# Deeper probability rings, value matmuls three steps behind, and the division by the softmax sums moved to GpSimd, in a one-core macaron block

### What is the reference?

```python
# x: (1, 2048, 128); 16 heads of 64; 2 shared and 8 routed experts, hidden size 512, float32
x = x + 0.5 * ffn(layernorm(x))
x = x + attn(layernorm(x))
x = x + 0.5 * ffn(layernorm(x))

def attn(x):
    kv = (x @ w_kv_down) @ w_kv_up
    k, v = kv[..., :1024], kv[..., 1024:]        # 16 heads of 64 each
    q = x @ w_q
    att = softmax(where(causal, einsum("bqhd,bkhd->bhqk", q, k) * 64 ** -0.5, -inf))
    return einsum("bhqk,bkhd->bqhd", att, v) @ w_out

def ffn(x):                                      # top 2 of 8 experts by x @ rW + rb
    shared = mean over 2 of gelu(x @ sW1 + sb1) @ sW2 + sb2
    moe = sum over 8 of w[:, e] * (gelu(x @ W1[e] + b1[e]) @ W2[e] + b2[e])
    return shared + moe
```

### What was edited?

The rings of probabilities grow: the full exponentials from 2 to 3 slots, the rounded ones from 4 to 6, the rests from 2 to 4. The value matmuls run 3 steps behind the scores, not 2, and the later lags move by one. The third slot of the full exponentials lies on the last quarter of the residual, which is stored to DRAM before the attention and loaded back at its end; two slots each of the other rings lie on memory of the second feed-forward layer's rest weights, which are therefore all loaded and split again for the second stage (10, not 6). `normalise` runs on POOL, in POOL's own order between the splits of keys, queries and values. The inverse sums are written to a DRAM row and broadcast from it, where they went through a row of `raw`. Two fills of constant rows on POOL move from behind the first feed-forward stage into it. The diff, without its unchanged stretches:

```diff
@@ -92,7 +92,8 @@
-    WEIGH_LAG, COPY_LAG, INVERT_LAG, NORM_LAG, PROJECT_LAG, RETURN_LAG = 2, 3, 6, 12, 14, 16
+    WEIGH_LAG, COPY_LAG, INVERT_LAG, NORM_LAG, PROJECT_LAG, RETURN_LAG = 3, 4, 7, 13, 15, 16
+    HI_RING, LO_RING, PROB_RING = 6, 4, 3
@@ -116,8 +117,8 @@
         V1 = TILES * (DH + 1)
-        W2_KEPT = ALL - 2 * V1 // HID
-        w2_lo_kept = sb("w2_lo_kept", [P, W2_KEPT, HT, P], F32R)
+        W2_OWN = ALL - 2 * V1 // HID
+        w2_lo_own = sb("w2_lo_own", [P, W2_OWN, HT, P], F32R)
         v_B = sb("v_B", [P, 2 * V1], F32R)
@@ -153,8 +154,12 @@
         MAX_AT = {"A": DH + 1, "B": 0}
-        prob_hi = w1_hi_flat[:, T:2 * T].rearrange("p (r c) -> p r c", c=BANK)
-        prob_lo = w1_hi_flat[:, 2 * T:2 * T + 2 * BANK].rearrange("p (r c) -> p r c", c=BANK)
+        w1_slots = w1_hi_flat[:, T:2 * T + 2 * BANK].rearrange("p (r c) -> p r c", c=BANK)
+        w2_slots = w2_lo_own[:].rearrange("p e h d -> p e (h d)")
+        prob_hi = [w1_slots[:, i, :] for i in range(4)] + [w2_slots[:, i, :] for i in range(2)]
+        prob_lo = [w1_slots[:, 4 + i, :] for i in range(2)] + [w2_slots[:, 2 + i, :] for i in range(2)]
         k_cross = {"A": xnT_lo, "B": sb("k_cross_B", [P, T], F32R)}
@@ -165,7 +170,7 @@
         v_stage = hbuf[:, 2:4, :].rearrange("p a (b d) -> p (a b) d", d=DH)
-        prob = hbuf[:, 0:2, :]
+        prob = [hbuf[:, i, :] for i in range(2)] + [resid[:, TILES - GQ:TILES, :].rearrange("p a c -> p (a c)")]
         oT = hbuf[:, 4:4 + GROUPS, :]
@@ -176,7 +181,6 @@
         inv_sums = sb("inv_sums", [DH, 2, BANK // DH])
-        inv_row = raw[96:97, :, :]
         inv_all = [w1_lo_flat[0:DH, ALL * HID - BANK:ALL * HID].bitcast(F32),
@@ -185,12 +189,16 @@
+        inv_row = nc.dram_tensor("inv_row", [2, BANK], F32).ap()
         w_rows = [nc.dram_tensor(f"w_rows_{f}", [E, T], F32).ap() for f in range(2)]
+        resid_rest = nc.dram_tensor("resid_rest", [P, GQ, P], F32).ap()
         def w2_lo(e):
-            if e < W2_KEPT:
-                return w2_lo_kept[:, e, :, :]
-            at = (e - W2_KEPT) * HID
+            if e < W2_OWN:
+                return w2_lo_own[:, e, :, :]
+            at = (e - W2_OWN) * HID
             return v_B[:, at:at + HID].rearrange("p (h d) -> p h d", d=P)
@@ -231,6 +239,7 @@
         w_stored = sem("w_stored")
+        resid_stored, resid_loaded = sem("resid_stored"), sem("resid_loaded")
         h_split, weighted, ffn_mm, ffn_added = sem("h_split"), sem("weighted"), sem("ffn_mm"), sem("ffn_added")
@@ -253,7 +262,7 @@
         CR_GELU, CR_Y, CR_YA, CR_HS = HT, 2, 8, 2 * HT
-        CR_ST, CR_PV, CR_O, CR_MX, CR_OP, CR_PS = 2, 4, 2, 2, 1, 2
+        CR_ST, CR_PV, CR_O, CR_MX, CR_OP, CR_PS = 2, HI_RING, 2, 2, 1, PROB_RING
         UNITS = 2 * GROUPS
@@ -281,7 +290,7 @@
             def load_w2(f, e):
-                n = e if f == 0 else ALL + e - W2_KEPT
+                n = f * ALL + e
                 if n >= 2:
@@ -344,6 +353,8 @@
             load_wpair(0)
+            sp.wait_ge(ffn_added, GROUPS)
+            sp.dma_start(resid_rest, resid[:, TILES - GQ:TILES, :]).then_inc(resid_stored, 16)
             duplicate("A", 0)
@@ -353,9 +364,10 @@
                 sp.wait_ge(inverted, unit + 1)
-                sp.dma_start(inv_row[:, u % 2, :], inv_sums[:, u % 2, :]).then_inc(inv_gathered, 16)
+                sp.dma_start(inv_row[u % 2].rearrange("(p c) -> p c", p=DH), inv_sums[:, u % 2, :])\
+                  .then_inc(inv_gathered, 16)
                 sp.wait_ge(inv_gathered, 16 * unit + 16)
-                sp.dma_start(inv_all[u % 2][:], inv_row[:, u % 2:u % 2 + 1, :].broadcast_to([1, DH, BANK]))\
+                sp.dma_start(inv_all[u % 2][:], inv_row[u % 2:u % 2 + 1, :].broadcast_to([DH, BANK]))\
                   .then_inc(inv_spread, 16)
@@ -382,6 +394,8 @@
                     sp.wait_ge(hi_ready, PIECES * 2 * PAIRS)
+                    for e in range(2):
+                        load_w2(1, e)
                     for e in range(T // HID):
@@ -392,16 +406,20 @@
             pair_body(PAIRS - 1, last=True)
+            sp.wait_ge(prob_split, 2 * NS * PAIRS + CR_PS)
+            sp.dma_start(resid[:, TILES - GQ:TILES, :], resid_rest).then_inc(resid_loaded, 16)
             spread_inverse(PAIRS, -1)
...
                 load_w1(1, e)
-            for e in range(W2_KEPT, W2_KEPT + 2):
-                load_w2(1, e)
-            store_weights(1)
-            for e in range(S, ALL):
+                load_w2(1, e - 2)
+                if e == 5:
+                    store_weights(1)
+                if e >= 5:
+                    spread_weight(1, 0, e - 3)
+            for e in range(ALL - 3, ALL):
+                if e >= ALL - 2:
+                    load_w2(1, e)
                 spread_weight(1, 0, e)
-                if S + 2 <= e < S + 4:
-                    load_w2(1, e - S - 2 + W2_KEPT + 2)
             spread_weights(1)
@@ -428,7 +446,6 @@
             def row_surroundings_A():
-                pool.wait_ge(rstd_ready, 2 * GROUPS)
                 pool.memset(k_rows["A"][DH:DH + 3, :].bitcast(F32), -1.0).then_inc(constant_parts, 1)
@@ -450,8 +467,8 @@
-            def rstd(norm):
-                for g in range(GROUPS):
+            def rstd(norm, groups=range(GROUPS)):
+                for g in groups:
                     tiles = slice(g * GQ, g * GQ + GQ)
@@ -469,7 +486,8 @@
                 pool.wait_ge(w2_loaded[e], 16 * f + 16)
-                pool.wait_ge(w2_hi_ready, e + 1)
+                if f == 0:
+                    pool.wait_ge(w2_hi_ready, e + 1)
                 pool.tensor_tensor(w2_lo(e), w2_raw(e), w2_hi[:, e, :, :].bitcast(F32),
@@ -488,9 +506,10 @@
                     lo_w1(0, e + 2)
+            pool.wait_ge(h_mm, ((GROUPS - 1) * ALL + T // HID) * HT)
+            row_surroundings_A()
             rstd(1)
             pool.wait_ge(ffn_mm, GROUPS)
-            row_surroundings_A()
             pool.memset(yT[:], 0.0).then_inc(yT_cleared, 1)
@@ -517,30 +536,53 @@
+            def normalise(p, u):
+                unit, g = UNITS * p + u, u % GROUPS
+                lo, hi = HALF["AB"[u // GROUPS % 2]]
+                pool.wait_ge(inv_spread, 16 * unit + 16)
+                if p > 0 and 0 <= u < GROUPS:
+                    pool.wait_ge(op_mm, GROUPS * (p - 1) + g + 1)
+                pool.tensor_tensor(oT[lo:hi, g, :], raw[0:DH, u % 2, :], inv_all[u % 2][:], ALU.mult)\
+                    .then_inc(normalised, 1)
+                pool.wait_ge(normalised, unit + 1 + CR_O)
             def pair_body(p, last=False):
...
                     split_v_B(p, half)
+                for u in range(-1 if p > 0 else 0, GROUPS - 1):
+                    normalise(p, u)
                 if not last:
...
                         split_lo("A", 2 * p + 2, m, p + 1)
+                for u in range(GROUPS - 1, UNITS - 1):
+                    normalise(p, u)
+                    if last and u < UNITS - 3:
+                        if u == GROUPS - 1:
+                            pool.wait_ge(pv_mm, 2 * NS * p + NS + CR_PV)
+                        for e in range(2 * (u - GROUPS + 1), 2 * (u - GROUPS + 1) + 2):
+                            split_w1(e)
+                        pool.wait_ge(w1_lo_ready, ALL + 2 * (u - GROUPS + 2))
...
             pair_body(PAIRS - 1, last=True)
-            pool.wait_ge(pv_mm, 2 * NS * (PAIRS - 1) + NS + CR_PV)
-            for e in range(T // HID):
-                split_w1(e)
-            rstd(2)
+            rstd(2, range(GROUPS - 1))
+            pool.wait_ge(rstd_ready, 3 * GROUPS - 1)
+            normalise(PAIRS, -1)
+            rstd(2, [GROUPS - 1])
             pool.wait_ge(pv_mm, 2 * NS * PAIRS + CR_PV)
+            lo_w2(1, 0)
             for e in range(T // HID, ALL):
...
                     second_choice(1)
-            for e in range(W2_KEPT, ALL):
+                lo_w2(1, e - T // HID + 1)
+            for e in range(ALL - T // HID + 1, ALL):
                 lo_w2(1, e)
@@ -647,10 +689,13 @@
                     act.wait_ge(st_mm, 2 * NS * p + n + 1)
-                    act.wait_ge(prob_split, 2 * NS * p + n - 2 + 1 + CR_PS)
-                    act.activation(prob[:, n % 2, 0:width], bank[n % 2][:, 0:width], ACT.Exp, scale=SCALE)
-                    act.wait_ge(pv_mm, 2 * NS * p + n - 4 + 1 + CR_PV)
-                    act.activation(prob_hi[:, n % 4, 0:width], bank[n % 2][:, 0:width], ACT.Exp, scale=SCALE)\
+                    if first and n == 2:
+                        act.wait_ge(resid_stored, 16)
+                        act.wait_ge(xn_ready, 2 * GROUPS)
+                    act.wait_ge(prob_split, 2 * NS * p + n - PROB_RING + 1 + CR_PS)
+                    act.activation(prob[(2 * NS * p + n) % PROB_RING][:, 0:width], bank[n % 2][:, 0:width], ACT.Exp, scale=SCALE)
+                    act.wait_ge(pv_mm, 2 * NS * p + n - HI_RING + 1 + CR_PV)
+                    act.activation(prob_hi[(2 * NS * p + n) % HI_RING][:, 0:width], bank[n % 2][:, 0:width], ACT.Exp, scale=SCALE)\
```

(30 more changed lines are left out.)

### What does the profiler show before the change?

The page is one execution under the profiler, slowest core; times in us unless marked ns, Lnnn a source line. Parts: engine busy times, 40 slices in busy tenths (PEclk is TensorE's granted clock), DMA queues, the critical chain, the costliest instruction groups (busy, mean ns, idle before and its releaser), DMA issues.

```text
span 1590.4 us, 22898 instructions
## 1 busy us (share of the span) xinstructions
PE 1487.8 (94%) x6972; PEld 1050.1 (66%) x6972; DVE 1237.5 (78%) x2221; ACT 1169.4 (74%) x2302; POOL 275.0 (17%) x233
## 2 busy tenths in 40 slices
PE   8999996899989999999999998998999986999998
PEld 6788884566656656656666665665665654788886
DVE  7977776687977887889788788797788866877776
ACT  5888883378678676786776867867777673888886
POOL 4400002432031030220211203203103021500000
PEclk8999998799999999999999999999999997999999
DMA  2411110132431432424324324243143332311111
GB/s 89 134 34 40 46 38 0 32 36 8 37 42 8 38 31 22 37 14 39 35 14 39 18 29 44 9 37 42 8 38 18 30 37 27 88 41 40 36 36 46
DMA packets 47941, 57.17 MB, mean 36 GB/s; under 512 B 14864, under 2 KB 30914, under 8 KB 45762
## 3 DMA queue, kind: packets, MB, share of 16 engines
q1 hardware_dynamic: 47840, 55.95, 26.8%
HBM read 28.94 MB, written 1.18 MB: 19 GB/s over the span
## 4 chain that ended last, share of the span: by engine, by line
PE 74%; DMA 9%; DVE 7%; issue 5%; ACT 4%; SPq 1%; POOL 0%; DVEq 0%; ACTq 0%; POOLq 0%
PE bank L1194 7%; DMA sums<-raw 7%; PE bank L1121 6%; PE bank L1171 6%; PE bank L1196 6%; PE bank L1195 6%; PE bank L1172 6%; PE bank L1031 5%; PE bank L978 5%; PE bank L1033 5%; PE bank L1032 5%; PE bank L979 5%; PE bank L980 5%; PE bank L1093 4%; PE bank L1098 2%
## 5 line engine op out<-in xcount | busy, mean ns | idle before, releaser
L651 ACT ACTIVATE hbuf<-bank 128x512 f32<-128x512 f32 (+3 forms) x640 | 342.5, 535 | 252.8 <-PE bank L1172 110.3
L904 DVE TENSOR_TENSOR w_hi<-hbuf,w_hi 128x512 fp32r<-128x512 f32 (+3 forms) x640 | 424.9, 665 | 100.2 <-ACT w_hi L653 57.5
L840 DVE TENSOR_REDUCE max_part<-bank 128x1 f32<-128x512 f32 (+3 forms) x640 | 378.5, 602 | 67.6 <-PE bank L1124 39.8
L653 ACT ACTIVATE w_hi<-bank 128x512 fp32r<-128x512 f32 (+3 forms) x640 | 340.2, 532 | 0.0
L573 ACT ACTIVATE hbuf<-bank,b1T 128x512 f32<-128x512 f32 x320 | 225.0, 703 | 57.8 <-PE bank L980 47.5
L1194 PE MATMUL bank<-w_hi,w_lo 128*65 128x512 f32 (+1 forms) x320 | 130.1, 407 | 30.9 <-DVE w_hi L904 29.3
L798 DVE TENSOR_TENSOR q_rows_B<-hbuf,q_cross_B 128x512 fp32r<-128x512 f32 x160 | 115.3, 728 | 52.3 <-ACT q_cross_B L575 51.8
L798 DVE TENSOR_TENSOR k_rows_B<-hbuf,k_cross_B 128x512 fp32r<-128x512 f32 x160 | 115.0, 729 | 44.5 <-ACT k_cross_B L575 44.4
L1121 PE MATMUL bank<-w_lo,w_hi 65*128 65x512 f32 (+2 forms) x320 | 138.9, 448 | 1.1 <-DVE max_part L840 0.5
L1171 PE MATMUL bank<-w_hi,w_lo 67*128 67x512 f32 (+1 forms) x320 | 128.0, 400 | 9.7 <-ACT w_hi L653 6.1
L1194 PE MATMUL bank<-w_hi,v_B 128*65 128x512 f32 (+1 forms) x320 | 124.7, 390 | 12.6 <-DVE w_hi L904 12.5
(11 more groups left out here) (155 smaller groups left out, 2863.6 us busy)
## 6 DMA issues: line engine op xcount, KB each, us to landing
qk_stage<-w_rows SPq DMA_DIRECT2D x64, 256.0 KB, 3.2
qk_stage<-in_L_ffn_W SPq DMA_DIRECT2D x28, 256.0 KB, 2.9
xnT_lo<-w_lo SPq DMA_DIRECT2D x8, 512.0 KB, 8.4
xnT_hi<-w_hi SPq DMA_DIRECT2D x8, 512.0 KB, 10.0
w_lo<-raw SPq DMA_DIRECT2D x32, 128.0 KB, 6.3
k_cross_B<-k_rows_B SPq DMA_DIRECT2D x8, 512.0 KB, 6.2
q_cross_B<-q_rows_B SPq DMA_DIRECT2D x8, 512.0 KB, 7.9
gate<-raw SPq DMA_DIRECT2D x32, 128.0 KB, 6.4
```

The source lines that it names most:

```text
L651: act.activation(prob[:, n % 2, 0:width], bank[n % 2][:, 0:width], ACT.Exp, scale=SCALE)
L653: act.activation(prob_hi[:, n % 4, 0:width], bank[n % 2][:, 0:width], ACT.Exp, scale=SCALE)\
L840: dve.reduce_max(max_part[:, i, part:part + 1], bank[ring[c % len(ring)]][:, 0:width], axis=AX.X)\
L904: dve.tensor_tensor(prob_lo[:, n % 2, 0:width], prob[:, n % 2, 0:width], prob_hi[:, n % 4, 0:width].bitcast(F32), ALU.subtract).then_inc(p ...
```

### How fast was the old version?

| | before |
|---|---|
| median of 3 executions | 1593.92 us (1592.99 to 1599.79) |
| profiled execution | 1592.22 us, span 1590.4 us |
| PE busy | 1487.8 us (94%) |
| DVE busy | 1237.5 us (78%) |
| ACT busy | 1169.4 us (74%) |
| POOL busy | 275.0 us (17%) |
| chain that ended last, by engine | PE 74%, DMA 9%, DVE 7%, issue 5%, ACT 4% |
| granted PE clock, 430 to 1180 us | 0.99 to 1.00 |

### Faster or slower?

Faster: a run takes 2.2% less time than it did.

| | before | after |
|---|---|---|
| median | 1594.89 us (4 runs) | 1560.44 us (4 runs, 1558.61 to 1562.21) |
| ratio to before | | 0.9782, 95% interval 0.9766 to 0.9797 |
| span of the profiled execution | 1590.4 us | 1560.4 us |
| PE busy | 1487.8 us | 1471.8 us |
| DVE busy | 1237.5 us | 1212.9 us |

What follows compares the result with a forecast made beforehand. The prediction took PE to set the pace in the attention, with small holes from handing steps between engines. Its terms summed as 32 + 4 + 4 - 1 = 39 us off, so 1555 us, range 1530 to 1582 us.

Steps and rivals of the forecast that it cites:

- The total, 39 us off, 1555 us: Whole kernel: 32 + 4 + 4 - 1 = 39 us less, so 1555 us; faster by over 0.5% had chance 0.88.
- 32 us of PE's wait for the split of the probabilities, and 4 us of smaller holes: Attention: 32 us of PE's 41.8 us wait for DVE's split goes, plus 4 us of holes too small to be recorded.
- 44 us of multiplies leave DVE: Attention: 64 multiplies of 0.684 us, each ahead of a split on DVE, move off it, freeing 44 us of its time.
- No cost on POOL, at 17% busy, unless its order makes a multiply late: POOL takes 64 multiplies of at most 1.3 us, 84 us, at no cost unless its order makes one late.
- 4 us from the earlier constant rows: Ahead of the attention: half of PE's 8.8 us wait for POOL's constant rows goes, 4 us; the last group's norm remains.
- 1 us for the ends of the attention, the saved quarter of the residual and four additional weight splits: Deeper lag at start and end, the saved residual quarter and four more weight splits on POOL cost about 1 us.
- The strongest way to the other side: POOL's multiplies late for PE's output projection, DVE slowed: 1.5 us stalls at 32 units, 48 us, about 1603 us; slower: 0.06.

### Why the prediction held in its number and failed in its reasons

The main cause of the gain is the route of one small transfer, the broadcast of the inverse sums to 64 partitions. Before, it read one partition of SBUF and took 6.3 us; in one such stretch the DMA engines were 62% busy and moved 21 GB/s. Out of DRAM it takes 2.8 us, at 14% and 48 GB/s. The transfers issued behind it were late before: duplicates of 512 KB of keys and queries, and behind those the 2 KB row of sums that DVE waits for in the middle of its program. With the DRAM row as the only edit the kernel took 1561.9 us, 32 us less than before, nearly all of the 34 us of the whole change. The whole change with only this undone took 1611.5 us, about 49 us more by the two ratios to before (1.0092 and 0.9782) and slower than the kernel before it.

The crowding alone is enough for the loss. With the DRAM row as the only edit and, beside it, a spare broadcast from one partition that nothing waits for in the attention, the inverse sums still arrived in 2.7 us and the kernel took 1604.0 us; DVE's wait for the row of sums went from 10.0 us to 44.4 us. The late arrival of the inverse sums themselves was the smaller part: DVE waited 10.8 us for it before and 1.4 us with the DRAM row, against 33.1 and 10.0 us for the row of sums.

The Trainium skill, page "SBUF — State Buffer", section "Door 1: The DMA port swizzle", says that a transfer's rate hangs on how many of the 16 ports its partitions reach, and gives 27.6 GB/s for partitions 0 to 3, which share one. As an estimate from that page, 128 KB by one port take 4.7 us; with the 1.7 us in which a 2 KB row lands in these traces it would be 6.4 us, and the measured broadcast took 6.3 us. The rate by number of partitions was not measured here, so that the port is the reason is argued, not shown.

Point by point:

- **The total, 39 us off, 1555 us.** Measured 1560.4 us, 34 us off by the medians. That it came out near is luck, of three errors that cancel. Edit by edit, the DRAM row gave 32 us where the prediction had nothing; rings, lag and the rest then gave 22 us where it had 39 for them and the freed DVE time; and the move of the multiplies to POOL, last, lost 21 us where it had no cost (1593.9, 1561.9, 1539.4, 1560.4 us).
- **The step that failed first: DMA was in no term.** The prediction priced the change of the row's route at zero, by silence. The profile of the kernel before had 26.8% of DMA time, the 9% of DMA in the chain that ended last, 7% of it the landing of the row of sums, and the broadcasts of 6.3 us. DVE's wait for the row of sums was 33.1 us before the change and 8.9 us after it.
- **32 us of PE's wait for the split of the probabilities, and 4 us of smaller holes, returned by deeper rings, the longer lag and freed DVE time.** The wait did go, from 41.8 us to none listed, but the DRAM row alone took it to 18.9 us. In the full change the rings and the longer lag are worth 15 us (1575.1 us without them, 1560.4 us with them). With the multiply left on DVE, rings, lag, the moved fills and the added weight splits together give 22 us on top of the DRAM row (1561.9 to 1539.4 us). The term was real and about half as large as put down.
- **44 us of multiplies leave DVE.** They left, and three quarters of the time came back as slower splits: with the deep rings the 640 splits took 418.6 us while DVE made the multiplies and 450.9 us while POOL made them, and DVE's busy time fell only from 1218.5 to 1212.9 us. With the old rings and the DRAM row, a 128 x 512 split went from 722 to 791 ns. The Trainium skill, page "SBUF — State Buffer", section "Who interferes with whom", says that a DVE instruction with two SBUF inputs contends with a GpSimd instruction that reads SBUF. The trace agrees: the splits, with two such inputs, grew, and the reductions out of PSUM stayed at 684 and 682 ns.
- **No cost on POOL, at 17% busy, unless its order makes a multiply late.** Its order did, once. In the last pair a multiply stood behind a weight split that waited for its load, and PE waited 13.2 us, then ran some 3 us at the lower of its two clock levels (0.50 granted). With the splits placed behind the next multiplies the kernel took 1545.2 us, 15 us less. With the multiply back on DVE it took 1539.4 us, 21 us less. The move to POOL is thus a loss of 21 us, of which some 15 us are this one place and 6 us are left for the slower splits and the rest.
- **4 us from the earlier constant rows.** PE's wait of 8.8 us for them is gone and its wait for the norms behind it grew from 15.1 to 19.3 us; the first row maximum is read 5.2 us earlier, at 275.3 us. This fits the term; no run has it alone.
- **1 us for the ends of the attention, the saved quarter of the residual and four additional weight splits.** The splits are six, not four: the second stage loads and splits 10 rests of second-layer weights, and the kernel before 4, not the 6 that the text on the change names. On POOL the splits into that memory are 12 over both stages, 6 before. PE waits 3.9 us for one of them, once. What all this costs in time was not measured.
- **The strongest way to the other side, 1603 us by late multiplies on POOL and slower DVE work.** Both parts of it happened in small. They did not decide the sign only because of the DRAM row: without that, the change was 0.9% slower, at 1611.5 us. The mechanism there was another one, though: DVE waited 61.8 us for the row of sums, and PE 30.7 us for the row maxima behind it, but 18.8 us for POOL's multiplies, 17.0 us of them the one place near the end.

Not separated were the ring sizes from the third step of lag. That the DRAM row is worth 32 us on the kernel before and 49 us in the full change is measured, and why it is worth more there is only argued: the wait near the end grows too, and the granted PE clock falls from 0.969 to 0.954 without the row. The number of partitions that the broadcast reads was not varied.

### What carries over to other kernels?

Price every transfer that a diff reroutes, however small: look at its landing time, its source's partitions, and which in-order engine waits for a transfer in the same queue. Here a broadcast from one partition cost more through the transfers behind it than through the wait for itself. A move of an SBUF-to-SBUF operation to GpSimd was worth a quarter of its time on VectorE, whose own work reads two SBUF tiles, and every place of it in GpSimd's order, behind loads above all, needs the same care as on a busy engine. A total that comes out near says little while its terms are untested: undo them one at a time.

### What did the runs show that was not expected?

- The same 47840 packets and 55.95 MB took 26.8% of the DMA engines' time with 64 broadcasts from one SBUF partition and 13.8% with those out of DRAM.
- Duplicates of 512 KB between partitions landed in 8.4 and 10.0 us among such broadcasts, and in 5.0 and 6.4 us without them.
- Deep rings moved the harm: with the broadcast from one partition put back into the full change PE waited 3.5 us for a split and 30.7 us for the row maxima behind it in DVE's order.
- One wait of 13.2 us near the end of the attention was worth 15 us of the kernel's time: no slack behind it took it up, and PE came out of it at a granted clock of 0.50 for some 3 us.
